# Moving more of a graph-attention kernel's pass A into the preceding convolution, and spreading the rest

**Trace summary.** One profiled execution on the slowest core, in us unless ns is written; L12 is line 12 of the kernel. 1 busy time (PEld: TensorE's weight loads), 2 busy tenths in 40 slices (PEclk: granted clock), 3 DMA queues, 4 the chain that ended last, 5 costly groups with the idle time before them and its releaser, 6 DMA issues. The chain is left out here.

```text
span 7085.1 us, 97585 instructions
## 1 busy us (share of the span) xinstructions
PE 6514.0 (92%) x35958; PEld 2574.2 (36%) x35958; DVE 5931.2 (84%) x8885; ACT 2795.4 (39%) x5266; POOL 1861.4 (26%) x1783
## 2 busy tenths in 40 slices
PE   6999999999999999999999999999999999999999
PEld 2333443334433343333433334333343333433334
DVE  6999579995799948999489994899948999499991
ACT  1444414443144532445224452244513445134450
POOL 2333123330233302333023330233302332033320
PEclk9999999999999999999999999999999999999999
DMA  5433144332344323443234432434224342344420
GB/s 116 112 108 101 48 103 112 108 98 56 98 112 109 93 61 97 110 116 87 56 102 108 117 83 59 105 108 117 74 62 109 109 117 66 70 109 112 112 60 5
DMA packets 298713, 656.42 MB, mean 93 GB/s; under 512 B 114298, under 2 KB 151162, under 8 KB 298234
## 3 DMA queue, kind: packets, MB, share of 16 engines
q1 hardware_dynamic: 298234, 650.17, 35.6%
HBM read 625.43 MB, written 24.58 MB: 92 GB/s over the span
## 5 line engine op out<-in xcount | busy, mean ns | idle before, releaser
L996 ACT ACTIVATE E<-pB 125x500 f32<-125x500 f32 x4336 | 2304.7, 585 | 2433.8 <-PE pB L529 2433.7
L716 DVE CUSTOM_DVE_ANT_0 pA<-pA,M 125x1000 f32<-125x1000 f32 x2088 | 2499.5, 1197 | 256.1 <-PE pA L477 209.7
L743 DVE SCALAR_TENSOR_TENSOR pB<-pB,MT 125x1000 f32<-125x1000 f32 x2168 | 2641.1, 1219 | 71.3 <-PE pB L516 69.8
L516 PE MATMUL pB<-FS,FO 96*125 96x500 bf16 x4336 | 1572.3, 411 | 121.5 <-ACT E L996 10.6
L477 PE MATMUL pA<-FO,FS 96*125 96x500 bf16 x4176 | 1315.3, 397 | 291.2 <-DVE cm L716 257.0
L1118 POOL TENSOR_SCALAR M<-A 125x1000 bf16<-125x1000 f32 x576 | 590.2, 1025 | 3344.1 <-issue 1548.5
L529 PE MATMUL pB<-FQ,FO 98*125 98x500 bf16 x4336 | 1295.8, 380 | 12.3 <-DVE pB L743 12.2
L658 PE MATMUL pB<-AT,M3S 125*64 125x500 fp8e4 x10368 | 1186.1, 377 | 37.6 <-DVE M3S L889 37.5
L540 PE MATMUL pO<-E,VA 125*17 125x500 f32 x9216 | 1191.5, 589 | 3.9 <-ACT E L996 3.9
L516 PEld LDWEIGHTS pB<-FS,FO 96*125 96x125 bf16 x4336 | 511.3, 135 | 1557.8 <-ACT E L996 1405.1
L1128 POOL TENSOR_SCALAR MT<-AT 125x1000 bf16<-125x1000 f32 x576 | 590.3, 1025 | 1510.5 <-issue 1471.4
(11 more groups left out here) (88 smaller groups left out, 2428.5 us busy)
## 6 DMA issues: line engine op xcount, KB each, us to landing
A<-in_adj SPq DMA_DIRECT2D x576, 437.5 KB
AT<-in_adj_turned SPq DMA_DIRECT2D x576, 437.5 KB
A<-in_adj SPq DMA_DIRECT2D x576, 50.8 KB
AT<-in_adj_turned SPq DMA_DIRECT2D x576, 50.8 KB
scratch<-E SPq DMA_DIRECT2D x48, 375.0 KB, 2.8
FO<-scratch SPq DMA_DIRECT2D x48, 375.0 KB, 12.5
FS<-scratch SPq DMA_DIRECT2D x288, 62.5 KB, 3.3
E<-in_x SPq DMA_DIRECT2D x48, 125.0 KB
```

What stands on the lines that cost most here:

```text
L516: last = mm(bank_b(k, u)[0:P, a, 0:C], FO[0:KS, h, P * i:P * i + P], FS[:, slot(k, 3), h, :], start=True, stop=True)
L716: v.tensor_tensor_reduce(pu, pu, banks(M16[:, p % 3, :]), 1.0, NEG, ALU.add, ALU.max, cm[:, p // NJ % 2, h, p % NJ:p % NJ + 1]).then_inc(m ...
L743: v.scalar_tensor_tensor(out=pu, in0=pu, scalar=0.0, op0=ALU.max, in1=MT[:, e % RING, u // PAIRS % 2, :].unsqueeze(1).broadcast_to([P, 2, C]),
L996: nc.scalar.activation(E[0:P, u % 4, C * a:C * a + C], bank_b(k, u)[0:P, a, 0:C], ACT.Exp, scale=0.2).then_inc(exp_done, 1)
```

**Old kernel.**

| what | value |
|---|---|
| median of 3 runs | 7090.04 us (7088.83 to 7091.26) |
| the profiled execution | 7086.9 us, span 7085.1 us |
| PE busy | 6514.0 us (92%) |
| DVE busy | 5931.2 us (84%) |
| ACT busy | 2795.4 us (39%) |
| POOL busy | 1861.4 us (26%) |
| DVE masked maximum of pass A (L716), one | 1197 ns |
| DVE relu and mask of pass B (L743), one | 1219 ns |

**Computes.**

```python
feats   = einsum('bnf,hfo->bhno', h, kernel)
f_self  = einsum('bnf,hfd->hbnd', h, attention_kernel)
f_other = einsum('bnf,hfd->hbdn', h, attention_kernel_2)
scores  = einsum('hbnd,hbdm->hbnm', f_self, f_other)
masked  = a * scores
masked  = where(masked >= 0, masked, 0.2 * masked) / sqrt(16)
masked  = masked + where(a == 0, -1e9, 0)
attn    = softmax(masked) * where(a == 0, 0, 1)
x = layernorm(x + relu(attn @ feats + bias))
# three times, relu after the first two:
H = A @ (H @ Wm.T) + H @ Ws.T + b
x = layernorm(x + H)
```

**Change tried.** 150 units of the next graph's pass A are placed in a graph's convolution, one at every fourth of its 648 slots from slot 48 on. The other 138 go with pass B's steps, five in eight, until none is left; after that pass B has three banks. The first graph does 60 units ahead and then one with each step. The queries' operand `FS` holds a whole graph with its shifts, where it held three chunks. The host hands over the inputs and weights turned, so that they are no longer turned on the chip. The projections of queries and keys move from the convolution into pass B's steps (one chunk in eight steps from step 232 on), two of their split operations move to GpSimd, and only the projections of values stay in the convolution, in three groups.

```diff
+AHEAD = 150
+FIRST = 60
+A_FROM = LAYERS * GROUPS * SLOTS - 4 * AHEAD
+QK_FROM = 232
+QK_EVERY = 8
+VALUES_AT = (40, 60, 80)
+def unit_a(b, s):
+    if b == 0:
+        n = FIRST + s
+        return n if n <= LAST_A else None
+    n = AHEAD + 5 * s // 8
+    return n if n <= LAST_A and 5 * (s + 1) // 8 > 5 * s // 8 else None
...
-        FS = sb("FS", [KS, 3, H, C], BF16)
+        FS = sb("FS", [KX, H, N], BF16)
...
+        def bank_a(b, n):
+            return pB[:, 1, :, :] if n < early(b) and n % 2 else pA[:, :, :]
+        def bank_b(b, s):
+            i = place_alone(b, s)
+            if i < 0:
+                return pB[:, s % 2, :, :]
+            return (pB[:, s % 2, :, :], pB[:, s % 2, :, :], pA[:, :, :])[i] if i < 3 else bank_b(b, s - 3)
...
-        STEP_FROM = 4 * SLOTS + 36
-        STEP_EVERY = 12
+        A_EVERY = 4
+        def unit_g(at):
+            n, r = divmod(at - A_FROM, A_EVERY)
+            return n if r == 0 and 0 <= n < AHEAD else None
...
+            def step(b, s):
+                if 0 <= s - 2 < ALL:
+                    exponent_b(b, s - 2)
+                n = unit_a(b, s)
+                if n is not None and n < ALL:
+                    scores_a(b, n)
+                values = s % 2 == 1 and 0 <= s - 5 < ALL
+                if values and not alone(b, s):
+                    values_b(b, (s - 5) // 2)
+                if n is not None and n % TILE_UNITS == 3:
+                    turn_shift(b, n // TILE_UNITS - 1)
+                if s % UNITS == 5 and s >= UNITS:
+                    turn_result(b, s // UNITS - 1)
+                c, r = projected(s)
+                if b + 1 < B and r == 0:
+                    project((b + 1) * NC + c)
+                if s < ALL:
+                    scores_b(b, s)
+                if values and alone(b, s):
+                    values_b(b, (s - 5) // 2)
...
             def between(b, l, j, s):
-                if l == 0 and b + 1 < B:
-                    c = b * NC + (NC + 2 * j + s // 36)
-                    if s % 36 == 4:
-                        turn_x(c)
-                    if s % 36 == 14:
-                        project(c)
-                    if s % 36 == 22:
-                        project_values(c)
+                at = (l * GROUPS + j) * SLOTS + s
+                if b + 1 < B and at in VALUES_AT:
+                    project_values(b + 1, VALUES_AT.index(at))
...
-                at = (l * GROUPS + j) * SLOTS + s - STEP_FROM
-                if b + 1 < B and at >= 0 and at % STEP_EVERY == 0 and at // STEP_EVERY < UNITS // 2:
...
-                    for r in (0, 1):
-                        step(b + 1, 0, at // STEP_EVERY * 2 + r)
+                n = unit_g(at)
+                if b + 1 < B and n is not None:
+                    step_a(b + 1, n)
```

More of the change, by code:

```diff
@@ L66, with alone_from, alone, early @@
 PART_O = (0, 1, 0, 1, 2, 0)
[L69 to L129, removed]
+ALL = NC * UNITS
+TILE_UNITS = NJ * H
+AHEAD = 150
+FIRST = 60
+SLOTS = 3 * T
+GROUP = T // GROUPS
+HALF = T // 2
+A_FROM = LAYERS * GROUPS * SLOTS - 4 * AHEAD
+LAST_A = ALL + 5
+DRAIN = ALL + 11
+QK_FROM = 232
+QK_EVERY = 8
+RELOAD = (242, 250, 258, 266, 274)
+VALUES_AT = (40, 60, 80)
[5 more added lines that the diff above has]
+    return n if n <= LAST_A and 5 * (s + 1) // 8 > 5 * s // 8 else None
+def alone_from(b):
+    return next(s for s in range(ALL) if all(unit_a(b, r) is None or unit_a(b, r) >= ALL for r in range(s, ALL)))
+ALONE = [alone_from(b) for b in range(2)]
+def alone(b, s):
+    return s >= ALONE[min(b, 1)]
+def early(b):
+    return FIRST if b == 0 else AHEAD
+def projected(s):
+    c, r = divmod(s - QK_FROM, QK_EVERY)
+    return (c, r) if 0 <= c < NC else (None, -1)
+def build(nc, xt, x, adj, adjt, qk, kernel, bias, wt, bb, out):
     scratch = nc.dram_tensor("scratch", (3, 2 * HD, N), BF16, kind="Internal").ap()
@@ new lines, in load_others @@
+            def load_others(b):
+                sp.wait_ge(*stored(b * NC + NC - 2))
+                sp.wait_ge(*stored(b * NC + NC - 1))
+                apart(sp)
+                if b >= 1:
+                    sp.wait_ge(sx_full, b * ALL * 2)
+                    apart(sp)
+                for g in range(6):
+                    sp.dma_start(FO[D * g:D * g + D, :, :],
+                                 scratch[PART_O[g], HD:2 * HD, :].rearrange("(h d) n -> d h n", h=H)
+                                 ).then_inc(fo_in, 16)
@@ L372, in load_turned, with load_rows @@
+            def load_rows(n):
+                if n >= 2:
+                    sp.wait_ge(m16_ready, n - 1)
+                    apart(sp)
+                b, p = divmod(n, NC * PIECES)
+                for rows in ROWS:
+                    sp.dma_start(A32[rows, p % 2, :], adj_v[b, p // NJ, p % NJ, rows, :]).then_inc(a_in[p % 2], 16)
+            def load_turned(n):
+                if n >= 2:
+                    sp.wait_ge(at_done, n - 1)
                     apart(sp)
+                b, e = divmod(n, NC * PIECES)
+                k, q = divmod(e, PIECES)
@@ new lines, in step_a @@
+            def step_a(b, n):
+                piece = b * NC * PIECES + n // H + 4
+                if n % H == 1 and n < ALL and piece < B * NC * PIECES:
+                    load_rows(piece)
+            def step(b, s):
+                n = unit_a(b, s)
+                if n is not None:
+                    step_a(b, n)
+                first = b * NC * PIECES
+                if s == 0:
+                    for e in (2, 3, 4):
+                        load_turned(first + e)
+                if s % 4 == 1 and s // 4 + 5 < NC * PIECES + 2 and first + s // 4 + 5 < B * NC * PIECES:
+                    load_turned(first + s // 4 + 5)
+                if s == 10 and b >= 1:
+                    store_result(b - 1)
+                if s == 100:
+                    if b >= 1:
+                        sp.wait_ge(y_out, b * 16)
+                        apart(sp)
+                    for h in range(2):
+                        sp.dma_start(X1_by_tile[:, h, :, :], x_v[b, :, HALF * h:HALF * h + HALF, :]
+                                     ).then_inc(x_res, 16)
+                if b + 1 < B:
+                    c, r = projected(s + 8)
+                    if r == 0:
+                        if c == 0:
+                            sp.wait_ge(fo_in, (b + 1) * 96)
+                            sp.wait_ge(fs_in[NC - 1], (b + 1) * 96)
+                            if b >= 1:
+                                sp.wait_ge(acc_full, b * (LAYERS * GROUPS))
+                            apart(sp)
+                        sp.wait_ge(proj_full, (b + 1) * NC + c)
+                        apart(sp)
+                        sp.dma_start(xTq, xt[b + 1, :, C * c:C * c + C]).then_inc(xq_in, 16)
+                    c, r = projected(s)
+                    if r == 5:
+                        store_parts((b + 1) * NC + c)
+                    if s in RELOAD:
+                        load_queries(b + 1, RELOAD.index(s))
@@ new lines, in _ @@
+            for dst, src in ((wqk[:, :], qk), (xTv, xt[0])):
+                sp.dma_start(dst, src).then_inc(xv_in, 16)
+            sp.dma_start(wv[:, :].rearrange("f (h d) -> f h d", h=H), kernel.rearrange("h f d -> f h d")
+                         ).then_inc(w_loaded, 16)
+            for e in range(2):
+                load_rows(e)
+            for n in range(NC):
+                store_parts(n)
+                load_queries(0, n)
+            load_others(0)
+            for e in range(2):
+                load_turned(e)
@@ new lines, in _ @@
+            for e in range(2, 4):
+                load_rows(e)
+            sp.dma_start(biasb[:, :], bias.rearrange("a b h d -> (a b h d)").partition_broadcast(P)
+                         ).then_inc(w_loaded, 16)
+            sp.wait_ge(consts, N_CONST)
+            apart(sp)
+            for i in range(2):
+                for m in range(2 * LAYERS):
+                    sp.dma_start(WD[F * i:F * i + F, m, F * i:F * i + F], wt[m]).then_inc(g_loaded, 16)
+                for l in range(LAYERS):
+                    sp.dma_start(bcol[F * i:F * i + F, l:l + 1], bb[l].unsqueeze(1)).then_inc(g_loaded, 16)
@@ new lines, in _ @@
+            for n in range(FIRST):
+                step_a(0, n)
+            for b in range(B):
+                for s in range(DRAIN):
+                    step(b, s)
+                if b + 1 < B:
+                    load_others(b + 1)
+                    sp.wait_ge(pv_done, (b + 1) * (NC * T))
+                    apart(sp)
+                    sp.dma_start(xTv, xt[b + 1]).then_inc(xv_in, 16)
+                    load_queries(b + 1, NC - 1)
+                    for n in range(AHEAD):
+                        step_a(b + 1, n)
@@ new lines, in take_misc, with project @@
+            def take_misc(sem, count):
+                if misc_free:
+                    pe.wait_ge(*misc_free.pop())
+                misc_free.append((sem, count))
+            pe.wait_ge(ident_step, 3)
```

(242 more changed lines are left out.)

512 lines of the change are left out of this document (196 added, 316 removed).

**After the run.** Run time went up by 1.3%.

The kernel after takes 7184.93 us (median of 4 runs, 7183.4 to 7185.41), the kernel before 7089.43 us on the same chip: 1.0134 times as long, 95% interval 1.0117 to 1.0152. It is slower by about 95 us.

The account below looks back on a forecast made before the run. VectorE paced the steps before, then pass B's loop through ScalarE's exponential; TensorE bound the convolution. Savings of 64 and 8 less costs of 6, 57 and 5 gain some 4 us a graph, 28 for seven, plus the start: 7055 us, 6880 to 7190.

Parts of the forecast that it names:

- 64 us a graph saved in the steps: Pass B's steps: with about 102 pass-A units fewer, they fall from 628 to 564 us a graph.
- 6 given back for query projections: Pass B's steps: the query projections moved there give back about 6 us a graph.
- 57 for the units: Convolution: 150 units placed singly cost about 79 us a graph instead of 22, so 57 more.
- 8 for projections leaving: Convolution: projections moved out of it save about 8 us a graph.
- 5 of waits: Convolution: waits for VectorE's message splits cost perhaps 5 us a graph.
- slightly shorter start: Start of the program: no longer turning inputs on the chip gains a little beyond the graphs' 28 us.
- a rival, that units in the convolution wait: Convolution: units wait for later-loaded operands and VectorE, 20 us more a graph, about 7200 us; slower had chance 0.34.
- the price from pairs: Convolution: a pair adds 0.92 us to its period; units placed singly should cost 0.5 to 0.55 us each.
- 2.1 us a step: Pass B's steps holding five units in eight: 16.6 us for eight steps, as against 2.32 each before.
- The reason for the small return: Pass B's steps: with two banks, ScalarE's exponential already spans 1.85 us a step without the values product, unit or not.

**Why the prediction was wrong.**

The prediction was a gain of 35 us, 7055 us; measured was a loss of 95. It had 64 us a graph saved in the steps and 6 given back for query projections, and 54 us a graph added to the convolution: 57 for the units, less 8 for projections leaving, and 5 of waits. It also had a slightly shorter start. The measured 7184.9 us lies just inside the stated range and near the 7200 us given for a rival, that units in the convolution wait. It came about in another way, so that nearness was luck.

**The main cause: a single unit of pass A in the convolution costs 0.69 us of TensorE and not 0.53.** I took the price from pairs, 0.92 us for two (a period of 3.64 us less 2.72), and added a little. Two things were missed. First, the 0.92 charged the convolution 2.72 us, the busy time of 24 products as modelled, where their starts span 2.651 us and a product in a long run takes 0.105. Second, a term was left out: every interruption of the convolution's products has a price of its own. A unit spans 0.567 us alone but adds only 0.991 - 0.567 = 0.424 as the second of a pair, so TensorE needs about 0.14 us more to get into and out of it, and 0.12 us more for the run of convolution products that follows. Singles pay it 150 times, pairs 75 times. So 150 units cost 103 us and not 79, and the 48 of before cost 27 and not 22: 76 us more where I had 57. The whole convolution went from 207.5 to 274.7 us, 67 us more where I had 54. Seven graphs make that 92 us of the 130 that the prediction missed; the start, below, makes nearly all of the rest.

The runs showed it twice. With the same 150 units two by two, the convolution fell from 274.7 to 259.3 us, and the kernel took 7073.9 us: 0.25% faster than before the change (ratio 0.9975, 0.9966 to 0.9985), with steps and start unchanged. With every unit cut to 16 keys, the convolution was still 220.1 us, as against 161.6 in the last graph, which has no units; each interruption kept 0.33 us with nearly no work in it. These prices add up: 161.6 us without units, 9.7 for the projections and the turning of shifts that were moved in with the units, and 150 x 0.69 for singles, 75 x 1.18 for pairs with their waits, or 150 x 0.33 for small units make 275, 260 and 221; measured were 274.7, 259.3 and 220.1. The Trainium skill, "TensorEngine Tiling (Array Packing)", Tiling Modes, Key Properties, says that changing the tiling mode drains TensorE; here the convolution's products use 64 columns, for one half of a bank's partitions or the other, and a unit's use 125. A drain at each switch would fit the measured 0.33 us, but no run here separates it from other costs, so the cause inside the interruption stays open. One other is to be seen: at both ends of a single unit the weight loads stand idle for 0.40 and 0.38 us and then start together with their product, where the second unit of a pair has its load 0.2 us ahead.

**The second cause: the start.** I expected it to shorten, and it took 24 us longer, with 7.6 us more in graph 0's steps. The first projection of values waits for two loads together, the weights and the bias, and the bias was issued behind 2.25 MB of operands (six loads of 375 KB) and 1.95 MB of the adjacency. The projection waited 46.8 us for it. With that load put first the first unit started at 76.8 us instead of 97.2, and the kernel took 7162.9 us (one run). This is 20 of the 32 us. From the first unit to pass B's first product it takes 78.5 us, 69.8 before, since 61 units stand ahead there instead of 54; this 8.7 us stayed with the load put first. In graph 0's steps, the query projections that moved there are of the size of the loss: graph 7, which has none, is 6.6 us shorter than the six before it. No run took them out alone.

**Right in size, partly for another reason: the steps.** I expected 58 us saved a graph and measured 57. But 11.5 of them are the lead-in, steps of pass A alone ahead of pass B's first product that I had not counted, and the steps themselves gave 45.3. The forecast was 2.1 us a step (its own sum, 16.6 / 8, is 2.08); steps fell from 2.357 us to 2.14 to 2.19. The reason for the small return was right as far as it was tried: with two banks pass B runs through ScalarE's exponential in a fixed loop. With the units in them cut to 16 keys, steps still took 1.95 us, though VectorE then had about 1.3 us of work in each, and TensorE's products waited for the exponential. No run gave these steps a third bank.

**What did not hold: that fewer units would be better.** After the result I thought that a unit costs more in the convolution than it returns in the steps. With 120 units there and six in eight steps the kernel took 7258.6 us, 74 more than with 150. The convolution lost 0.71 us a unit, but the steps gained 1.07. A unit in a step that also holds the values product lengthens that step from 1.95 to 2.38 us, or to 2.78 if the step ahead has one too; a unit in the other kind of step leaves it at 1.85 to 1.89. The price of a unit in the steps goes by its place, and the average of the change, 57 us for 102 units, doesn't tell what the next one is worth.

**The rival I named was wrong as well.** I had the other side as units waiting in the convolution for late operands and for VectorE, 20 us a graph. The units' price and the projections, which cost 17.7 us there before and 6.0 after with their interruptions, make 76.2 - 11.7 = 64.5 of the 67.2 us. The turning of nine more tiles' shifts, which moved in with the units, took 2.8 us more (3.7 instead of 0.9), so nothing to speak of is left for waits.

TensorE's busy time would not have told any of this: in the convolution of the kernel with pairs it is 99.2 us of 100 (950 to 1050), in that with singles 99.8, for the same work in 15 us less. The weight loads' busy time differs more, 44.3 us of 100 with pairs and 37.4 with singles. The Trainium skill, "Trainium Kernel Development and Optimization", Performance Expectations, calls the busy time of matmuls a bad metric for the distance to the roofline; the 99.2 and 99.8 us of these traces agree.

**What to carry to other kernels.**

Before small pieces of one matmul stage are laid between the products of another, measure the period of the pattern itself, from start to start, at two run lengths: the slope is a product's price and the rest is the interruption's. Then put the pieces in groups as large as their buffers allow (two, here). A step that two loops can limit gives back only the distance to the second loop, so read how long it takes where the first has nothing to do. And a wait on one counter for two loads is as late as the later one: look where in the queue both stand.

**What the runs showed of the hardware.**

Each return of TensorE from a unit of 125 columns to the convolution's 64-column products cost about 0.12 us in the run that followed, whether of 8, 16 or 24 products (0.964, 1.808 and 2.651 us). Two products of eight columns with their weight loads held TensorE for 0.21 us, as against 0.567 us for two of 500. I had taken such a switch to be nearly free.
